# The last tile of x without padding, in eight small transfers per half

### What is the reference?

```python
h = jax.nn.sigmoid(x @ w + b)        # x 512x10202, w 10202x32, b 32
y_pred = jax.nn.sigmoid(h @ w.T)     # 512x10202
```

### Which lines change?

The last of the 80 tiles has 90 rows of x and 38 of padding. It leaves the big array and comes as an array of its own, `x_tail`, with 90 rows per half. SyncE loads it in eight transfers of 15, 14, 13, 12, 11, 10, 9 and 6 rows of 1 KB, issued between the two long loads of the half. The second long load brings 39 tiles in place of 40. TensorE's matmul on the last tile waits for all eight and contracts over 90 rows in place of 128. The stores are not touched.

```diff
-CUTS = [0, 40, TILES]
+CUTS = [0, 40, TILES - 1]
+
+TAIL_ROWS = [15, 14, 13, 12, 11, 10, 9, 6]
+TAIL = VOCAB - (TILES - 1) * P
...
@@ block.sync
                     begin, end = CUTS[c] * HB, CUTS[c + 1] * HB
+                    if c == CHUNKS - 1:
+                        row = 0
+                        for rows in TAIL_ROWS:
+                            sp.dma_start(x_sb[row:row + rows, end:end + HB],
+                                         x_tail[half, row:row + rows, :]).then_inc(x_tail_loaded, 16)
+                            row += rows
                     sp.dma_start(x_sb[:, begin:end], x[half, :, begin:end]).then_inc(x_loaded[c], 16)
...
@@ block.tensor
+                    if c == CHUNKS - 1:
+                        pe.wait_ge(x_tail_loaded, (half * 16 + 16) * len(TAIL_ROWS))
+                        step = nc.tensor.matmul(partial_ps[(GROUPS - 1) * D:GROUPS * D, :],
+                                                wb_sb[0:TAIL, (TILES - 1) * D:TILES * D],
+                                                x_sb[0:TAIL, (TILES - 1) * HB:TILES * HB],
+                                                start=False, stop=True)
                     step.then_inc(x_used, 1)
...
@@ kernel, on the host
+    x_all = x_all.reshape(HALVES, P, TILES, HB)[:, :, :TILES - 1]
...
-        "x": np.ascontiguousarray(x_all).reshape(HALVES, P, TILES * HB),
+        "x": np.ascontiguousarray(x_all).reshape(HALVES, P, (TILES - 1) * HB),
+        "x_tail": np.ascontiguousarray(x.reshape(HALVES, HB, VOCAB)[:, :, (TILES - 1) * P:].transpose(0, 2, 1)),
```

More of the change, by code:

```diff
@@ L25 @@
 PIECES = [[[(0, STRIPS)], [(0, STRIPS)]], [[(0, 2), (2, STRIPS)], [(0, STRIPS)]]]
-assert HALF_PAIRS % PAIR_BUFFERS == 0 and TILES * HB == BTILES * STRIPS * STRIP
+assert HALF_PAIRS % PAIR_BUFFERS == 0 and sum(TAIL_ROWS) == TAIL and TILES * HB == BTILES * STRIPS * STRIP
 F32 = mybir.dt.float32
@@ L30, with autoencoder @@
 ACT = mybir.ActivationFunctionType
-def autoencoder(nc, x, wb, y):
+def autoencoder(nc, x, x_tail, wb, y):
     with ExitStack() as ctx:
@@ L63, in autoencoder @@
         x_loaded = [sem(f"x_loaded{c}") for c in range(CHUNKS)]
+        x_tail_loaded = sem("x_tail_loaded")
         masks_cleared = sem("masks_cleared")
```

### What does the profiler show before the change?

The page is one execution under the profiler, slowest core; times in us unless marked ns, Lnnn a source line. Parts: engine busy times, 40 slices in busy tenths (PEclk is TensorE's granted clock), DMA queues, the critical chain, the costliest instruction groups (busy, mean ns, idle before and its releaser), DMA issues.

```text
span 106.8 us, 1163 instructions
## 1 busy us (share of the span) xinstructions
PE 60.6 (57%) x504; PEld 27.1 (25%) x504; DVE 3.9 (4%) x5; ACT 39.3 (37%) x44; POOL 2.1 (2%) x11
## 2 busy tenths in 40 slices
PE   0069001991009959999999997799999700000000
PEld 0069000450004524333334654333333100000000
DVE  0007400000000010000000001000000000000000
ACT  4000000000000016999999200499999960000000
POOL 5200000000000000000000000000000000000000
PEclk9999975599755999999999999999999965555555
DMA  3999979997999699988978999899979999999940
GB/s 69 391 522 491 430 307 491 491 491 298 430 491 491 292 445 491 491 368 368 482 321 367 459 428 474 367 459 443 443 334 427 486 427 445 419 443 459 459 183 15
DMA packets 1442, 43.21 MB, mean 405 GB/s; under 512 B 160, under 2 KB 160, under 8 KB 160
## 3 DMA queue, kind: packets, MB, share of 16 engines
q1 hardware_dynamic: 1440, 43.18, 95.3%
HBM read 22.28 MB, written 20.89 MB: 404 GB/s over the span
## 4 chain that ended last, share of the span: by engine, by line
PE 31%; DMA 28%; ACT 18%; ACTq 1%; DVE 1%; SPq 1%; issue 1%
DMA x_sb<-x 28%; ACT x_sb L183 16%; PE logits_ps L153 16%; PE logits_ps L136 14%; PE logits_ps L143 1%; ACT y_sb L183 1%; ACT h_sb L178 1%; ACTq L34 1%; DVE partial_sb L168 1%; SPq L89 0%; SPq L83 0%; ACTq L177 0%
## 5 line engine op out<-in xcount | busy, mean ns | idle before, releaser
L153 PE MATMUL logits_ps<-wT_sb,h_sb 32*128 32x512 f32 x160 | 33.9, 634 | 1.5 <-ACT h_sb L178 1.2
L136 PE MATMUL logits_ps<-x_sb,wb_sb 128*32 128x256 f32 x320 | 20.9, 425 | 15.2 <-DMA x_sb<-x 15.2
L183 ACT ACTIVATE y_sb<-logits_ps 128x1024 f32<-128x1024 f32 x20 | 18.4, 1124 | 1.2 <-PE logits_ps L153 1.2
L183 ACT ACTIVATE x_sb<-logits_ps 128x1024 f32<-128x1024 f32 x20 | 18.4, 1124 | 1.2 <-PE logits_ps L153 1.2
L153 PEld LDWEIGHTS logits_ps<-wT_sb,h_sb 32*128 32x128 f32 x160 | 11.5, 183 | 23.1 <-ACT x_sb L183 10.3
L136 PEld LDWEIGHTS logits_ps<-x_sb,wb_sb 128*32 128x32 f32 x320 | 10.8, 122 | 25.4 <-DMA x_sb<-x 16.1
L178 ACT ACTIVATE h_sb<-logits_ps,wb_sb 128x256 f32<-128x256 f32 x2 | 0.9, 474 | 43.3 <-PE logits_ps L143 43.3
L124 PE MATMUL logits_ps<-ident,wb_sb 128*128 128x128 f32 x20 | 4.5, 422 | 6.3 <-DMA wb_sb<-wb 6.3
L124 PEld LDWEIGHTS logits_ps<-ident,wb_sb 128*128 128x128 f32 x20 | 4.1, 227 | 6.3 <-issue 6.3
L163 DVE COPY wT_sb<-logits_ps 128x1024 f32<-128x1024 f32 (+1 forms) x3 | 3.0, 1043 | 8.8 <-PE logits_ps L124 8.8
L168 DVE COPY partial_sb<-logits_ps 128x256 f32<-128x256 f32 x2 | 0.9, 426 | 53.6 <-PE logits_ps L136 53.6
(11 more groups left out here) (1 smaller groups left out, 0.1 us busy)
## 6 DMA issues: line engine op xcount, KB each, us to landing
x_sb<-x SPq DMA_DIRECT2D x4, 5120.0 KB, 19.7
y<-y_sb SPq DMA_DIRECT2D x2, 5101.0 KB, 21.1
y<-x_sb SPq DMA_DIRECT2D x1, 5101.0 KB, 19.2
y<-x_sb SPq DMA_DIRECT2D x1, 3053.0 KB, 16.2
y<-x_sb SPq DMA_DIRECT2D x1, 2048.0 KB, 14.4
wb_sb<-wb SPq DMA_DIRECT2D x1, 1280.5 KB, 5.4
```

The lines of the kernel that those rows point to most:

```text
L136: step = nc.tensor.matmul(partial_ps[g * D:(g + 1) * D, :], wb_sb[:, t * D:(t + 1) * D], x_sb[:, t * HB:(t + 1) * HB], start=t < GROUPS, s ...
L153: step = nc.tensor.matmul(logits_ps[:, n % PAIR_BUFFERS, i, :], h_sb[rows, b * P:(b + 1) * P], wT_sb[rows, j * BANK:(j + 1) * BANK], start ...
L183: nc.scalar.activation(y_home[half][:, b, m * PAIR * BANK:(m + 1) * PAIR * BANK], logits_ps[:, n % PAIR_BUFFERS, :, :], ACT.Sigmoid).then_ ...
```

### How fast was the old version?

| | |
|---|---|
| time, median of 3 runs | 108.25 us (107.82 to 108.45) |
| the profiled execution: time / span | 108.54 / 106.8 us |
| busy: PE, PEld, ACT, DVE, POOL | 60.6, 27.1, 39.3, 3.9, 2.1 us |
| HBM read, written | 22.28 MB, 20.89 MB |
| granted TensorE clock, mean | 0.84 of full speed |

### What did the forecast say?

DMA was taken to bound the kernel, the engine whose queue empties last setting the end. 108.25 us minus 0.6 shed by that engine, with 0.15 given back for the next engine, made 107.8 us, range 107.2 to 108.9.

### Did it help?

The edit cost 1.0% of the run time.

| | before | after |
|---|---|---|
| median, 16 runs each | 108.13 us (107.41 to 108.75) | 109.73 us (108.27 to 111.05) |
| the profiled execution: time / span | 108.54 / 106.8 us | 109.34 / 107.6 us |

The ratio is 1.0101, with a 95% interval of 1.0072 to 1.0129: slower by 1.0%, clear of noise.

The account below looks back on a forecast made before the run.

Parts of the forecast that it names:

- DMA bounds the kernel and TensorE does not: Whole kernel: DMA queue occupied 95.3% of the span, the end waiting 18.8 us for the last store; TensorE off the end.
- That the eight issues are hidden, since the first load of that half holds the queue to about 45 us: Second half: eight more issues, about 3.0 us, start at 38.1 us while the first load, issued near 25, occupies the queue.
- That the engine left out of all eight sheds 0.6 us and sets the end: Kernel's end: the engine without small transfers sheds 8 KB per half, 0.6 us in all, and is the last engine.
- the assumed 0.8 us: On an engine getting the small packets: 32 more of them at an assumed 25 ns each cost 0.8 us.
- The rival named for the slower side: Kernel's end: the last engine gets the small packets and sheds nothing, paying 0.8 us, for 109.0 us; slower given 0.22.

### Why was the prediction wrong?

**The cause.** The second half's second long load was issued 3.7 us later, at 41.8 us in place of 38.1, and the DMA queue, which bounds this kernel from start to end, ran short of work: 356 GB/s in place of 410 between 38 and 46 us. That is 0.43 MB not moved, 1.05 us of transfer, and the kernel took 1.1 us more (ratio 1.0101): the queue had no idle stretch later in which to make it up. Of the 3.7 us the eight issues of the small transfers took 3.0; the other 0.7 is the wait for TensorE before them, which ended later; its granted clock between 34 and 38 us was 0.72 in place of 0.87. It was 0.72 as well with the small transfers behind the long load, where nothing was lost. Three runs show the cause. With the same small transfers issued behind the long load the kernel took 108.02 us beside 108.11 of before (ratio 1.0009, 0.997 to 1.0048), so the order alone is worth 0.9%, 1.0 us. With the old padded load and only its issue held back to 42.9 us it took 110.68 us (ratio 1.0175, 1.0107 to 1.0242): the delay costs with no small transfer near it. With the small transfers ahead of the long load in the first half alone it took 107.97 us (0.9982, 0.9955 to 1.0009): there the load ahead lasts until 18 us, and the long one, issued at 5 us, is not late.

**What a late issue costs is more than idle engines.** In the changed kernel's stretch from 38 to 46 us engines stood idle for 0.4 us each, and the long packets that came next took 0.8 us per engine more than usual. With the issue alone held back, the first packets after the gap took 0.5 us per engine more; behind small transfers in the first half, with no gap, 0.3 us. The 0.8 is about the sum of the two, an estimate from these traces. Why packets are slow at either place is not shown.

**DMA bounds the kernel and TensorE does not: right.** The last wait was 18.8 us before and 18.9 after. TensorE and ScalarE ran 0.7 us later, with the stores issued 0.7 us later, in the changed kernel, and 0.6 us later with the small transfers behind the long load, and only the first was slow.

**That the eight issues are hidden, since the first load of that half holds the queue to about 45 us: this step failed.** The duration of the issues was right (3.0 us forecast, 3.04 measured). What was wrong was the end of the cover. 19.7 us of landing is the time of the last of sixteen engines, and the load was issued at 24.4 us, not 25. In the trace of before, fifteen of the sixteen had completed it by 42.5 us and one at 44.1. The other side of the comparison was put at the issue, but data flows only later: the first packet of the long load started 1.0 us after its issue at 41.8, and as long after the 42.9 of the held-back one. So in the changed kernel the fifteen engines had their last long packet behind them between 41.9 and 42.9 us, the small packets filled up to 0.4 us, and the long load's packets began between 42.8 and 44.0: from 42.0 to 43.9 us only 8 to 15 of the 16 had a packet under way. How much cover there really was can be worked out from the delay alone: 4.8 us later cost 1.9 us by the ratio and 2.6 by the medians, so about 2 to 3 us were covered, less than the 3.7 us by which the change delays the load. The margin was small: the same load issued 0.6 us late (38.7 us, with the small transfers behind it) lost nothing.

**That the engine left out of all eight sheds 0.6 us and sets the end: this failed too, in the second part.** With no load of the last tile at all (its columns left out of the sum) the kernel took 107.17 us (0.9917, 0.989 to 0.9944), so 8 KB per half off every engine are worth 0.9 us, no less than the forecast 0.6. But an engine that gets no small transfer has the same work in that kernel as in the one with the eight small transfers behind the long load, and the two are 0.9% apart by their ratios (107.17 and 108.02 us). So the left-out engine does not set the end alone; the others, once loaded with small transfers, do as much. The profile said that one engine was a packet behind; it did not say which, and the forecast took the favourable one for the likeliest. The traces tell more: in the changed kernel the engine that ended the second half's first load last, at 43.8 us, then took four small packets before its next long one, and so did the late engine of the first half with the small transfers behind the long load (31.4 to 31.6 us). It is neither left out of all eight nor in all of them; that it is the same engine that ends last is not shown. The Trainium skill ("DMA: Bandwidth & Descriptors", section "Latency and other measured facts") says engines 7 and 15 are usually slower, but calls the likely reason special to transfers whose descriptors software writes (SWDGE), and these are issued by SyncE. No row here names the late engine.

**The price of the small transfers, which no row gave: about as large as the assumed 0.8 us.** Between no load of the tile (107.17 us) and the eight transfers issued behind the long load (108.02) lie 0.85 us. For an engine in all eight, 16 data packets at the 46 ns that the trace shows for 1 KB are 0.74 us, and 16 completions at 9 ns 0.14. These bytes took 0.6 us inside the long packets, so splitting them off gives back about 0.3 us of what the left-out rows save. That the sum of 0.88 meets the 0.85 is in part luck: the late engine above has only half of these packets, and the slow long packets behind a group of small ones, 0.3 to 0.4 us per engine in the first half, are not in it. In one transfer of 90 rows in place of eight the kernel took 107.48 us against 108.06 (0.9936, 0.9908 to 0.9965), so dropping the padding pays, 0.6 to 0.7 us, when it costs one issue. It differs from the changed kernel in two ways at once, issues and completions; how much of its gain over the eight behind the long load (0.7%) is completions, how much another spread of the rows over engines and how much shorter delays of the packets behind was not taken apart. The Trainium skill says the same ("DMA: Bandwidth & Descriptors", section "Rules for kernel authors"): many small transfers are to be coalesced into one large one. These runs agree, with a ratio of 1.0101 for eight and 0.9936 for one in the same place.

**The rival named for the slower side had the wrong mechanism.** It was an engine loaded with packets at 25 ns each, for 109.0 us. The measured slowdown comes from when a load was issued, and the forecast held that term for nothing. It is the sum's missing term: about 1.0 us, the 0.9% between the two orders of issue.

### What carries over to other kernels?

When a queue bounds a kernel, each new issue ahead of a long transfer is a delay of that transfer, and it must be compared with what the engines still hold, engine by engine, at the time data would begin to flow, here 1.0 us after the issue; the landing of a load is the time of its slowest engine and overstates the cover. Issue the long transfer first and the small ones behind it, or bring them in one transfer. To find such a gap, compare the GB/s of a stretch several packets long, since the DMA share counts slow packets as busy.

### What did the runs show of the hardware?

A transfer of 15 to 6 rows put one row on each of as many engines: 180 rows gave 180 completions (1,800 packets against 1,440). The Trainium skill ("DMA: Bandwidth & Descriptors", section "Why a DMA increments its semaphore by 16 and not by 1") says that the number of engines is the largest up to 16 that divides the rows; the counts agree, for 90 rows with fifteen completions as well, and which engines they are no run here shows.

A packet of 1 KB took 46 ns and one of 40 KB 1.51 us, 38 ns per KB. The long packet next behind a group of eight small transfers was stretched even where the queue was never dry: in the first half of the changed kernel to as much as 2.1 us. After the gap of the held-back load, with no small packet, the first sixteen took 1.5 to 2.5 us.

One thing stays open. Where loads end and stores begin, between 46 and 62 us, long packets took 1.1 to 1.3 us per engine more than usual in three traces (before, changed, held-back load), single ones up to 3.3 us, 0.6 us with the small transfers behind the long load, and 0.2 us in the other three. No run shows why, or how often it happens in either kernel, so single profiled executions differ by it, and that it has no part in the difference of the medians is not shown. The readings above rest on these medians together with the stretch before 46 us.
